# An attention and expert kernel: the setup in another order, the last batch's rows in the key stack, unread products on TensorE

## The chip, the cores and the metric

The kernel runs on one core of one Trainium2 chip. The metric is the device time of one execution in microseconds. TensorE multiplies, VectorE, ScalarE and GpSimd work on elements, and SP, ScalarE and GpSimd issue DMAs.

## What is computed

One transformer layer with adaptive normalisation: 8 batches of 512 tokens of width 256, attention over a local window and over 64 pooled latents with gates for both, a residual, a second normalisation, and a layer of 16 experts, each of which takes at most 320 of the tokens that are routed to it. `ga`, `gb` and the scales and shifts come from a small product of `L0_c` with `L0_wmod`, called the modulation here.

```python
mod = (_silu(L0_c) @ L0_wmod).reshape(L0_c.shape[0], 6, 1, -1)
sa, ca, ga, sb, cb, gb = (mod[:, i] for i in range(6))
ga = (2 * (ga >= 0) - 1) * jnp.maximum(jnp.abs(ga), 0.25)   # gb alike
h = _layernorm(x) * (1 + ca) + sa
x = x + ga * attention(h)      # local window of 64 + latents, gated, @ w_out
h = _layernorm(x) * (1 + cb) + sb
# softmax gate, best expert of 16, first 320 tokens of each expert
y = combine(relu(dispatch(h) @ w1) @ w2)
x = x + gb * y
```

## The kernel before

There are two blocks of code with a barrier between them: attention with routing, then the experts. Each engine's program is written out by hand in its own function, and engines meet only at semaphores, so an instruction that waits holds all that stands behind it on its engine.

**Steps and slots.** The attention block is a software pipeline of steps: "pro" (the setup), "first" (step 0), six of kind "mid", "last", and "epi". A step has 17 slots, and in each slot an engine first runs its `head` function and then the jobs of the table `SLOT_JOBS`. In step s the scores and the softmax of batch s run (`scores_k`, `weigh_values`), beside the projections of batch s+1 (jobs T, Q, K, V) and the output part of batch s-1 (OT, WO, H, LG, LOC). Job T turns the normalised rows; WO is the product with `w_out`, H turns the second normalised rows, LG makes the gate's logits, LOC the place of each token in its expert. In "epi" only the output part of the last batch is left, and each of its steps waits for the one before.

**Key and query stacks.** Q and K are split into three bf16 parts each. VectorE and GpSimd make the parts (`part_rest`, `third_part`, the last subtraction on GpSimd), and SP copies them by 24 DMAs per batch into two stacks, `q_stack` and `k_stack`, one pair per parity (`fill_stack`, line 1324): four groups of six, q and k of the first 8 heads, then of the last 8. `scores_q` (lines 615 and 619) multiplies stack by stack for the row maxima, and VectorE reduces them (`take_max`, line 1035). The maxima are turned by TensorE, copied to `mx_t` (line 1053) and sent by SP beside the query stack (`max_beside_q`, line 1314); `scores_k` (line 652) reads them there, for heads 0 to 7 from slot 0 and for heads 8 to 15 from slot 8.

**Setup.** SP loads inputs and weights in the order of its `prelude`; the modulation's matrix `wmod` lies in the still unused second query stack. TensorE makes 4 of the 12 chunks of the modulation at once, since the first normalisation needs them, and the other 8 at the end of "pro", behind the scores of heads 0 to 10 (line 248). VectorE turns these into gates in step 0 (`mod_gates`), TensorE transposes them (`mod_o`), ScalarE copies them out of the bank `PV`, and VectorE blanks `PV` (line 1189) before it takes weighted values. `set_blanks` on VectorE writes constants and casts masks (lines 1135 to 1151).

**Zeros.** The rows for the experts, `xs_d` in DRAM, are cleared by 20 DMAs of 515 KB from ScalarE's queue (`zero_slots`, line 187): four in slot 8 of "pro", and one in each of slots 5, 6, 7 and 9 to 13 of steps 0 and 1. GpSimd scatters the routed rows over them from step 1 on (line 1249).

**Passage.** The tile `rows` holds a batch's second normalised rows and its residual, and is the source of the scatter. SP loads the residual and the batch's modulation rows `mod_bc` into their tiles only once the scatter of the batch before has read them (line 1386):

```python
sp.wait_ge(scattered.sem, scattered.at(b - 1, NT))
sp.dma_start(x1[:, :, :], xv[b]).then_inc(xres_in.sem, 16)
```

In "epi" the two halves of the latents are added by VectorE and GpSimd (line 436); on GpSimd that stands behind the scatter of batch 6.

**Experts.** For each expert the rows are loaded and transposed (line 1509), multiplied with `w1` and `w2` in three products of split halves each (line 1516), and scattered to the output.

## Time and profile before

| | |
|---|---|
| median of 3 runs | 768.4 us (768.17 to 768.66) |
| the profiled execution | 769.4 us, span 767.7 us |
| TensorE busy | 662.1 us, 86% |
| VectorE busy | 538.0 us, 70% |
| ScalarE, GpSimd busy | 414.2 us and 346.9 us |
| mean granted TensorE clock | 0.927 |
| moved by DMA | 122.56 MB, 160 GB/s |

The span runs from the first to the last instruction; the profiled execution's own time is 1.7 us longer. Setup takes up to about 60 us, steps 0 and 1 follow, then steps of about 50 us each, the passage from 464 to 502 us, and the experts. In a timeline row, `[4.50 <-DMA k_stack<-parts]` says that the engine was idle for 4.50 us and what released it. Matmuls are pipelined: the price of one in a row of them is the distance of the starts. PEclk is the granted clock as a share of 2.4 GHz.

### The profile page before, as it was taken

To read this page: it belongs to the slowest core of one execution; us is meant where nothing else is said; L and a number is where in the kernel's file an instruction comes from. 1 tells how busy PE (TensorE), PEld (TensorE's weight loads), DVE (VectorE), ACT (ScalarE), POOL (GpSimd) and SP (SyncE) were. 2 spreads that over 40 slices of the span, in tenths; PEclk is the share of its full clock that TensorE was granted. 3 is DMA by queue.
4 is the path that set the end of the run, shared out by engine and by line. 5 is a ranking of instruction groups with operands and counts; after the bars stand their busy time and mean duration, and the time that the engine had idled before them with its cause. 6 is when DMAs were issued, how large, how long until landed. Compare 5 with 4: busy or idle time off the path is not lost. (4 is left out here: it accounts for less than half of the span.)

```text
span 767.7 us, 22569 instructions
## 1 busy us (share of the span) xinstructions
PE 662.1 (86%) x8943; PEld 575.6 (75%) x8943; DVE 538.0 (70%) x1475; ACT 414.2 (54%) x864; POOL 346.9 (45%) x354
## 2 busy tenths in 40 slices
PE   4676899899899899898998695369999999999995
PEld 3555677677778677686777564269999999999994
DVE  6835487778988889889877364286677756776662
ACT  3304666556766667666665561064556546564550
POOL 3201124334335354343453243224757766677756
PEclk9857899889999999999999778579999999999998
DMA  7751984935435356163361237175676766666411
GB/s 210 204 129 47 232 213 130 277 112 174 138 122 150 93 176 172 60 188 111 129 187 57 88 117 238 56 229 188 214 232 190 237 198 221 208 212 212 144 45 47
DMA packets 99050, 122.56 MB, mean 160 GB/s; under 512 B 8973, under 2 KB 87912, under 8 KB 98962
## 3 DMA queue, kind: packets, MB, share of 16 engines
q1 hardware_dynamic: 79186, 92.88, 41.4%
q0 software_dynamic: 6656, 17.89, 6.3%
q10 hardware_dynamic: 13120, 10.55, 5.2%
q8 instruction: 64, 1.05, 0.6%
q14 instruction: 24, 0.20, 0.1%
HBM read 64.31 MB, written 28.45 MB: 121 GB/s over the span
## 5 line engine op out<-in xcount | busy, mean ns | idle before, releaser
L831 ACT ACTIVATE p_t<-bank 128x512 f32<-128x512 f32 x128 | 76.3, 596 | 92.9 <-PE bank L652 92.7
L1632 DVE SCALAR_TENSOR_TENSOR h_l<-bank,h_h 128x320 fp32r<-128x320 f32 x128 | 62.4, 488 | 72.4 <-ACT h_h L1593 68.7
L1223 POOL TENSOR_TENSOR parts<-rest,parts 128x512 bf16<-128x512 f32 x32 | 37.2, 1164 | 109.3 <-DVE parts L893 109.3
L1035 DVE TENSOR_REDUCE nmx<-bank 128x4 f32<-128x384 f32 x128 | 66.6, 549 | 23.6 <-PE bank L619 23.1
L1516 PE MATMUL bank<-h_h,w_h 128*128 128x320 f32 x256 | 80.5, 314 | 1.9 <-DVE h_l L1632 0.7
L1516 PE MATMUL bank<-xt_h,w_h 128*128 128x320 f32 x256 | 79.9, 312 | 1.5 <-DVE xt_l L1627 1.5
L1516 PE MATMUL bank<-xt_h,w_l 128*128 128x320 f32 x256 | 79.6, 311 | 0.0
L1516 PE MATMUL bank<-xt_l,w_h 128*128 128x320 f32 x256 | 79.6, 311 | 0.0
L1516 PE MATMUL bank<-h_l,w_h 128*128 128x320 f32 x256 | 79.1, 309 | 0.0
L1516 PE MATMUL bank<-h_h,w_l 128*128 128x320 f32 x256 | 79.1, 309 | 0.0
L794 ACT ACTIVATE bank<-mask_k 128x512 f32<-128x512 bf16 x126 | 75.6, 600 | 0.7
L1593 ACT ACTIVATE h_h<-bank 128x320 fp32r<-128x320 f32 x128 | 56.1, 438 | 30.8 <-PE bank L1516 30.8
L615 PE MATMUL bank<-mask_q,ident_b 128*32 128x384 bf16 x512 | 47.4, 360 | 25.5 <-DVE nmx L1035 16.7
L1688 POOL DMA_INDIRECT gb<-mod_rows,gate_row x48 | 59.5, 1240 | 17.7 <-issue 17.4
L652 PE MATMUL bank<-q_stack_or_weights,k_stack 99*128 99x64 bf16 x1024 | 54.0, 198 | 8.1 <-issue 3.5
L1601 ACT ACTIVATE y_t<-bank 128x320 f32<-128x320 f32 x32 | 14.0, 438 | 83.2 <-PE bank L1516 83.2
L652 PEld LDWEIGHTS bank<-q_stack_or_weights,k_stack 99*128 99x128 bf16 x1024 | 41.0, 101 | 20.8 <-issue 6.0
L1693 POOL DMA_INDIRECT out_rows<-y_s,token x48 | 47.4, 988 | 18.6 <-issue 18.6
L1235 POOL TENSOR_TENSOR sr<-sr,rstat 128x128 f32<-128x128 f32 (+3 forms) x32 | 23.1, 723 | 67.2 <-DVE rstat L929 67.2
L1516 PEld LDWEIGHTS bank<-h_h,w_h 128*128 128x128 f32 x256 | 48.0, 188 | 5.5 <-issue 5.5
L619 PEld LDWEIGHTS bank<-k_stack,q_stack_or_weights 96*32 96x32 bf16 x2048 | 40.8, 102 | 13.4 <-issue 6.8
L1516 PEld LDWEIGHTS bank<-xt_h,w_h 128*128 128x128 f32 x256 | 48.6, 190 | 1.9 <-DVE xt_l L1627 1.9
(240 smaller groups left out, 1905.7 us busy)
## 6 DMA issues: line engine op xcount, KB each, us to landing
q_stack_or_weights<-in_L_ffn_w SPq DMA_DIRECT2D x32, 1024.0 KB, 7.4
q_stack_or_weights<-parts SPq DMA_DIRECT2D x96, 128.0 KB
k_stack<-parts SPq DMA_DIRECT2D x96, 128.0 KB
expert_in<-zero ACTq DMA_DIRECT2D x20, 515.0 KB
residual<-expert_in SPq DMA_DIRECT2D x16, 259.0 KB
xin<-in_L_attn_x SPq DMA_DIRECT2D x8, 512.0 KB, 6.1
rows<-in_L_attn_x SPq DMA_DIRECT2D x8, 512.0 KB, 3.6
out_rows<-rows SPq DMA_DIRECT2D x8, 512.0 KB, 4.0
```

The source lines that it names most:

```text
L615: mm(r[QB * a:QB * a + QB, 0:NT * SEEN], ident_b[:, QB * a:QB * a + QB], mask_q[:, :, :], start=True, stop=False, skip_group_check=True)
L619: last = mm(r[QB * a:QB * a + QB, t * SEEN:(t + 1) * SEEN], q_st[p][0:KS_ROWS, h, w * QB:(w + 1) * QB], k_st[p][0:KS_ROWS, h * S + w * QB: ...
L652: last = mm(r[:, w * W:(w + 1) * W], k_st[p][:, h * S + w * W:h * S + w * W + 2 * W], q_st[p][:, h, w * W:(w + 1) * W], start=False, stop= ...
L794: nc.scalar.activation(S2[h % 2][:, :], mask_k[:, :, :], ACT.Copy).then_inc(s2_masked.sem, 1)
L831: nc.scalar.activation(p_t[slot % NPT][:, :], S2[slot % 2][:, :], ACT.Exp).then_inc(exp_ready.sem, 1)
L1035: v.tensor_reduce(nmx[:, :, h], S1[n % 2][:, 0:NT * SEEN].rearrange("p (t j) -> p t j", t=NT), AX_X, ALU.max, negate=True).then_inc(s1_fre ...
L1223: g.tensor_tensor(parts[m][:, 2, :], rest[m % 2][:, :], parts[m][:, 1, :], ALU.subtract).then_inc(p3_ready.sem, 1)
L1516: last = mm(dst, l, r, start=(n == 0), stop=(n == len(terms) - 1))
L1593: nc.scalar.activation(h_h[:, m, :], UP[m % NU][:, 0:CAP], ACT.Relu).then_inc(hh_ready.sem, 1)
L1632: v.scalar_tensor_tensor(h_l[:, m, :], UP[m % NU][:, 0:CAP], 0.0, h_h[:, m, :].bitcast(F32), ALU.max, ALU.subtract).then_inc(h_split.sem, 1)
L1688: g.indirect_dma_start(gb[p][0:n, i, :], None, mod_d.rearrange("b r d -> (b r) d"), bass.IndirectOffsetOnAxis(gate_row[p][0:n, i:i + 1], 0 ...
L1693: g.indirect_dma_start(out.rearrange("b s d -> (b s) d"), bass.IndirectOffsetOnAxis(token[p][0:SR[i], i:i + 1], 0), y_s[p][0:SR[i], i, :], ...
```

## The change

It has three parts. **Setup:** `wmod`'s first part is loaded ahead of `wq`; the last 8 modulation chunks are made in two halves, one before the first scores and one before head 8; `set_blanks` gives its blanks and casts to GpSimd; gates, their transposition, copy and the blanking of `PV` stand one or two slots earlier; a projection waits for each half of the split rows by itself; the zeros go out as 3 in slot 1 of "pro", then in slots 8 to 15 of step 0 and slots 0 to 2 and 8 to 13 of step 1. **Passage:** the last batch's rows and modulation rows lie in `k_stack0`, which is free in step "last"; SP loads them in slot 2 of that step, and VectorE adds both halves of the latents in "epi". **Unread products:** `keep_busy` and three plain loops put products on TensorE whose result nobody reads, 8 and 7 in the setup, 8, 22, 5 and 34 in "epi", and 8 at the experts' start.

```diff
-            ZERO_AT = (5, 6, 7, 9, 10, 11, 12, 13)
+            ZERO_AT = [(0, i) for i in range(8, 16)] + [(1, i) for i in (0, 1, 2, 8, 9, 10, 11, 12, 13)]
...
-            h2, x1 = rows[:, :, 0:D], rows[:, :, ROW_X:ROW_X + D]
+            last_rows = k_s[0][:, 0:2 * NT * ROW].bitcast(F32).rearrange("p (t c) -> p t c", t=NT)
+            last_mod_bc = k_s[0][:, 2 * NT * ROW:2 * NT * ROW + 2 * 3 * D].bitcast(F32).rearrange("p (r d) -> p r d", r=3)
+            def rows_of_batch(b):
+                return last_rows if b == B - 1 else rows
...
-                        pe.wait_ge(hTl_ready.sem, hTl_ready.at(b, KD))
-                        mm3(r[:, :], halves(hi, lo, c0, P), halves(hT_h, hT_l, 0, S)).then_inc(ring_full, 1)
+                        mm3(r[:, :], halves(hi, lo, c0, P), halves(hT_h, hT_l, 0, S),
+                            lambda k: pe.wait_ge(hTl_ready.sem, hTl_ready.at(b, k + 1))).then_inc(ring_full, 1)
...
                         last.then_inc(sem("cond_turned"), 1)
+                        for _ in range(8):
+                            mm(S1[1][:, 0:P], ident[:, :], ident[:, :], start=True, stop=True)
                         pe.wait_ge(sem("silu_ready"), 1)
...
+                    def keep_busy(n):
+                        for _ in range(n):
+                            mm(S1[0][:, :], ident_b[:, :], mask_k[:, :, :], start=True, stop=True)
                     def head(kind, s, c, slot):
+                        if kind == "epi" and slot in IDLE:
+                            keep_busy(IDLE[slot])
...
-                        if kind == "first" and slot == 2:
+                        if kind == "first" and slot == 0:
                             pe.wait_ge(sem("mod_o_ready"), 3)
...
+                        if kind == "pro" and slot == 1:
+                            for _ in range(7):
+                                mm(S1[1][:, 0:P], ident[:, :], ident[:, :], start=True, stop=True)
...
+                            pe.wait_ge(wm_in[1], 16)
+                            for chunk in range(4, 8):
+                                modulation(PV, chunk)
                             for at in range(17):
+                                if at == 15:
+                                    for chunk in range(8, 12):
+                                        last = modulation(PV, chunk)
+                                    last.then_inc(sem("mod_rest"), 1)
                                 s1_jobs(0, 0, S1_NEXT.get(at, []))
-                            pe.wait_ge(wm_in[1], 16)
-                            for chunk in range(4, 12):
-                                last = modulation(PV, chunk)
-                            last.then_inc(sem("mod_rest"), 1)
+                    IDLE = {0: 8, 7: 22, 13: 5, 16: 34}
...
-                        if kind == "pro" and slot == 8:
+                        if kind == "pro" and slot == 1:
                             act.wait_ge(sem("zero_set"), 1)
-                            zero_slots(nc.scalar, range(4))
+                            zero_slots(nc.scalar, range(3))
...
                     def job_WO(job, b, p, j):
-                        dve.wait_ge(modbc_in.sem, modbc_in.at(b, 1))
+                        if b == B - 1:
+                            dve.wait_ge(last_mod_in, 16)
+                        else:
+                            dve.wait_ge(modbc_in.sem, modbc_in.at(b, 1))
...
+                            if kind == "epi":
+                                add_latent(dve, v, s - 1, 1)
...
-                        if kind == "first" and slot == 1:
+                        if kind == "first" and slot == 0:
                             mod_gates()
-                        if kind == "first" and slot == 3:
+                        if kind == "first" and slot == 2:
                             dve.wait_ge(sem("mod_rows_ready"), 1)
                             v.memset(PV[:, :], 0.0).then_inc(pv_blank, 1)
...
+                        g.tensor_copy(ident_b[:, :], ident[:, :]).then_inc(blanks, 1)
+                        g.tensor_copy(tri[:, :], tri_f).then_inc(blanks, 1)
...
+                        g.memset(sr[:, :, :, :], 0.0).then_inc(blanks, 1)
...
+                        sp.dma_start(wmod_f[:, :, 0:2 * D], rows_of(wmod)[:, :, 0:2 * D]).then_inc(wm_in[0], 16)
                         sp.dma_start(wq_f, rows_of(wq)).then_inc(wq_in, 16)
-                        sp.dma_start(wmod_f[:, :, 0:2 * D], rows_of(wmod)[:, :, 0:2 * D]).then_inc(wm_in[0], 16)
...
+                            if slot == 2 and kind == "last":
+                                sp.wait_ge(s2_full.sem, s2_full.at(b, H))
+                                sp.dma_start(x1_of(B - 1), xv[B - 1]).then_inc(last_x_in, 16)
+                                sp.dma_start(last_mod_bc, mod_d[B - 1, 0:3, :].unsqueeze(0).to_broadcast([P, 3, D])).then_inc(last_mod_in, 16)
-                            if slot == 0:
+                            if slot == 0 and kind != "epi":
...
+                    for _ in range(8):
+                        mm(YA[0][:, 0:P], ident[:, :], ident[:, :], start=True, stop=True)
                     transpose_rows(0, 0, 0)
```

Order on TensorE at the end of "pro" and the start of step 0, before (line 248 is a modulation product, 615 and 619 are scores of a head for the maxima, 648 opens the scores that the softmax reads):

```order
L469 MATMUL bank1<-ident_b,mx_parts0 128x128 x4
L615 MATMUL bank0<-mask_q,ident_b 32x384 x4
L619 MATMUL bank0<-k_stack0,q_stack_or_weights0 32x96 x16
L615 MATMUL bank1<-mask_q,ident_b 32x384 x4
L619 MATMUL bank1<-k_stack0,q_stack_or_weights0 32x96 x16
L248 MATMUL bank4<-c_t,q_stack_or_weights1 128x8 x16
L615 MATMUL bank0<-mask_q,ident_b 32x384 x4
```

and after the change, at the first place, ahead of the scores of head 0 (637 and 641 are the scores' lines now):

```order
L532 MATMUL bank7<-hbar,wgk_s 128x64 x2
L538 MATMUL bank5<-wgv_s,hbar 128x128 x2
L248 MATMUL bank4<-c_t,q_stack_or_weights1 128x8 x8
L637 MATMUL bank0<-mask_q,ident_b 32x384 x4
L641 MATMUL bank0<-k_stack0_or_last_rows,q_stack_or_weights0 32x96 x16
```

The second place on TensorE after the change, between the scores of head 7 and those of head 8:

```order
L637 MATMUL bank1<-mask_q,ident_b 32x384 x4
L641 MATMUL bank1<-k_stack0_or_last_rows,q_stack_or_weights0 32x96 x16
L248 MATMUL bank4<-c_t,q_stack_or_weights1 128x8 x8
L637 MATMUL bank0<-mask_q,ident_b 32x384 x4
L641 MATMUL bank0<-k_stack0_or_last_rows,q_stack_or_weights0 32x96 x16
L489 MATMUL bank1<-ident_b,mx_parts0 128x128 x4
```

The sixteen modulation products in a row have become two rows of eight, the second one still ahead of the turned maxima.

Order on TensorE through the passage, before:

```order
L469 MATMUL bank<-ident,pv_s 128x128 x4
L469 MATMUL bank<-ident,o 128x128 x8
L574 MATMUL bank<-wout_s,d_t 128x256 x8
L469 MATMUL bank<-ident,rows 128x128 x8
L587 MATMUL bank<-gate_t,d_t 128x16 x8
L594 MATMUL bank<-onehots_behind_zeros,tri 128x64
L596 MATMUL bank<-onehots_behind_zeros,ones_b 128x64 x3
L597 MATMUL bank<-seen,ones_b 128x64
```

and after, where line 710 is an unread product:

```order
L489 MATMUL bank<-ident,pv_s 128x128 x4
L710 MATMUL bank<-mask_k,ident_b 128x512 x8
L489 MATMUL bank<-ident,o 128x128 x8
L596 MATMUL bank<-wout_s,d_t 128x256 x8
L710 MATMUL bank<-mask_k,ident_b 128x512 x22
L489 MATMUL bank<-ident,k_stack_or_last_rows 128x128 x8
L609 MATMUL bank<-gate_t,d_t 128x16 x8
L710 MATMUL bank<-mask_k,ident_b 128x512 x5
L616 MATMUL bank<-onehots_behind_zeros,tri 128x64
L618 MATMUL bank<-onehots_behind_zeros,ones_b 128x64 x3
L619 MATMUL bank<-seen,ones_b 128x64
L710 MATMUL bank<-mask_k,ident_b 128x512 x34
```

Each of the four groups of unread products stands ahead of an instruction that waits for VectorE, GpSimd or the block's end, and the rows turned by H now lie in the key stack's tile.

Order on ScalarE's queue early in the setup, before (746 is the first of the three parts of Q and K):

```order
L807 ACTIVATE wv_h<-o 128x576
L809 ACTIVATE wg_h<-p_t 128x256
L746 ACTIVATE parts<-bank 128x512 x4
L818 ACTIVATE mask_q<-pr_t 128x384
L819 ACTIVATE mask_k<-pr_t 128x512
```

The same place on ScalarE's queue after the change:

```order
L845 ACTIVATE wv_h<-o 128x576
L847 ACTIVATE wg_h<-p_t 128x256
L187 DMA expert_in<-zero 640x1x206 x3
L784 ACTIVATE parts<-bank 128x512 x4
L855 ACTIVATE mask_q<-pr_t 128x384
```

Three blocks of zeros stand ahead of the parts now; before, four stood some twenty instructions later, behind the values of the first batch.

## Rows read from the trace of the kernel before

**Rows 1.** Timeline of TensorE, setup: start us, duration us, line, operation [idle <-releaser].

```profile
35.61 0.51 PE L615 MATMUL bank<-mask_q,ident_b 128*32 128x384 bf16 x4 [4.50 <-DMA k_stack<-parts]
...
48.12 0.51 PE L615 MATMUL bank<-mask_q,ident_b 128*32 128x384 bf16 x4 [4.01 <-DMA k_stack<-parts]
...
51.01 7.00 PE L248 MATMUL bank<-c_t,q_stack_or_weights 128*128 128x8 f32 x32
...
60.19 1.65 PE L469 MATMUL bank<-ident,xin 128*128 128x128 f32 x8
```

**Rows 2.** Timeline of SP's DMA issues in the setup; the duration is the issue's.

```profile
23.48 3.91 SPq L1324 DMA_DIRECT2D q_stack_or_weights<-parts  x6
...
31.43 9.02 SPq L1324 DMA_DIRECT2D q_stack_or_weights<-parts  x6
...
49.98 2.13 SPq L1314 DMA_DIRECT2D q_stack_or_weights<-mx_t  x3
```

**Rows 3.** Timeline of ScalarE's DMA issues in the setup.

```profile
30.96 4.03 ACTq L187 DMA_DIRECT2D expert_in<-zero  x3
```

**Rows 4.** Timeline of VectorE and of GpSimd in the setup.

```profile
21.77 0.43 DVE L893 CAST parts<-rest 128x512 bf16<-128x512 f32 x1
...
22.89 0.85 DVE L893 CAST parts<-rest 128x512 bf16<-128x512 f32 x1
...
22.29 1.17 POOL L1223 TENSOR_TENSOR parts<-rest,parts 128x512 bf16<-128x512 f32 x1 [11.16 <-DVE parts L893]
```

**Rows 5.** Stretches: length, busy PE PEld DVE ACT POOL, PEclk, DMA share, GB/s.

```profile
90.00:110.00 20.00, 18.06 (x442) 13.27 (x446) 14.57 (x41) 13.47 (x27) 2.89 (x4) 0.91 0.98 234
481.00:487.50 6.50, 5.54 (x24) 4.98 (x24) 0.89 (x3) 1.19 (x2) 0.00 (x0) 0.50 0.00 0
```

**Rows 6.** Timeline of TensorE, first step.

```profile
59.34 0.61 PE L648 MATMUL bank<-mask_k,ident_b 128*128 128x512 bf16 x1
59.74 0.64 PE L652 MATMUL bank<-q_stack_or_weights,k_stack 99*128 99x64 bf16 x8
...
62.56 0.39 PE L648 MATMUL bank<-mask_k,ident_b 128*128 128x512 bf16 x1
62.79 0.40 PE L652 MATMUL bank<-q_stack_or_weights,k_stack 99*128 99x64 bf16 x8
...
67.81 0.30 PE L469 MATMUL bank<-ident,mod_o 128*64 128x128 f32 x1 [1.61 <-DVE mod_o L1073]
...
75.30 0.80 PE L475 MATMUL bank<-hT_h,wq_h 128*128 128x512 f32 x1 [2.32 <-DVE bank L1189]
...
91.59 0.39 PE L652 MATMUL bank<-q_stack_or_weights,k_stack 99*128 99x64 bf16 x8 [3.47 <-issue]
```

**Rows 7.** Waits of TensorE from 120 to 180 us: total, times, longest.

```profile
PE bank L652 <- DMA q_stack_or_weights<-mx_t: 3.4, 1, 3.4
```

**Rows 8.** Timeline of TensorE, second step: two operations that the passage has too.

```profile
116.45 1.07 PE L469 MATMUL bank<-ident,o 128*128 128x128 f32 x8
...
126.84 3.70 PE L574 MATMUL bank<-wout_s,d_t 128*128 128x256 f32 x16
```

**Rows 9.** Timeline of TensorE, passage from attention to experts.

```profile
467.18 1.62 PE L469 MATMUL bank<-ident,o 128*128 128x128 f32 x8 [3.02 <-POOL o L436]
468.73 4.81 PE L574 MATMUL bank<-wout_s,d_t 128*128 128x256 f32 x16
481.15 1.97 PE L469 MATMUL bank<-ident,rows 128*128 128x128 f32 x8 [7.60 <-DVE rows L990]
483.89 3.57 PE L587 MATMUL bank<-gate_t,d_t 128*128 128x16 f32 x16 [0.78 <-ACT d_t L780]
...
502.62 1.54 PE L1509 MATMUL bank<-ident,xg 128*128 128x128 f32 x6 [13.06 <-DMA xg<-expert_in]
```

**Rows 10.** Timeline of VectorE and of SP in the passage.

```profile
473.77 0.69 DVE L956 TENSOR_TENSOR rows<-bank,mod_bc 128x512 f32<-128x512 f32 x1 [7.76 <-DMA mod_bc<-mod_rows]
...
499.53 0.38 SPq L1461 DMA_DIRECT2D xg<-expert_in  x1
```

More of the change, by code:

```diff
@@ L801, in head @@
                     def head(kind, s, c, slot):
-                        if kind == "first" and slot == 3:
+                        if kind == "first" and slot == 1:
                             act.wait_ge(sem("mod_transposed"), 1)
@@ L1254, in head @@
                             g.drain()
[L1255 removed]
+                        if slot == 0 and kind in ("mid", "last"):
                             add_latent(pool, g, s - 1, 1)
```

86 lines of the change are left out of this document (48 added, 38 removed).

## The prediction

> **What bounds the kernel now.** I read the page first, then the timelines of the places that the change touches, then the stretches. From 502.6 us to the end TensorE runs the experts almost without a break, and nothing of the change lies there but the first microseconds. What can move is when that stage begins. Ahead of it lie the setup (to 60 us), eight steps, and a passage (464 to 502 us) in which one chain runs from engine to engine. In the setup TensorE waits 4.50 us for the first half of the key stack, 4.01 us for the second, and right behind that spends 7.00 us on modulation products that no score needs [rows 1]. The second half is late because SP's third group of six DMAs took 9.02 us where the first took 3.91 [rows 2], while ScalarE's queue was sending four blocks of zeros [rows 3]. In the first step TensorE waits 1.61, 2.32 and 3.47 us [rows 6], in the second 3.4 us for rows of maxima [rows 7]. In the passage it waits 3.02, 7.60 and 13.06 us [rows 9], and half of its products run at the lower clock level: the stretch 481 to 487.5 shows 0.50, which is 1.2 of 2.4 GHz [rows 5].
>
> The sum is made against the profiled execution, 769.4 us (span 767.7 and 1.7 around it), which lies 1.0 above the median of the runs, 768.4. The forecast is the sum less that 1.0.
>
> **The change part by part. Setup.** (a) The modulation's last 8 chunks are cut into 4 and 4 and stand in the two waits for the key stack, so 7.00 us leave the chain [rows 1]. Their source is among the loads at the kernel's start, and the first wait begins only at 31.1 (35.61 less 4.50). Each half is 3.5 us; the first fits under 4.50. The second would fit under 4.01, but (b) shortens that wait, so I charge 0.5: -6.5, between -7.0 and -4.5.
> (b) Three blocks of zeros now go out at about 20 us, ahead of the key stack's fills, and none beside the third group. The third group falls from 9.02 to about 3.9 [rows 2], -5.1. Against that, the three issues stand on ScalarE's queue ahead of the four activations that start the fills: between 0.3 and 4.0 us (the three of [rows 3], which ran beside SP's issues); I take 0.9, since SP issues nothing then. The zeros still in flight cost the first group about 1.0. Together -3.2, between 0 and -5.1.
> (c) With the products gone something else comes last: the maxima. SP begins to send them at 49.98, needs 2.13, and the next transposes stand at 60.19 [rows 1, 2]. Less the 7.00 that is 3.2 us, and the maxima must land in it; their landing lies between 1 and 3.4 (the wait in [rows 7]). The gate steps on VectorE now also stand ahead of those transposes, since TensorE turns `mod_o` in slot 0 and not in slot 2. I add 1.7 for both, between 0 and 3.5.
> (d) The blank writes go from VectorE to GpSimd, which idles 11.16 us before its first third part at 22.29 [rows 4]. GpSimd's prices for them are not in the trace; at its 1.17 us for 512 elements the largest, 2,048 elements, is 4.7 us and all of them about 8, so they fit. Free for VectorE, which then reaches the score maxima before the stack does: priced at nothing, since the second half still comes last; between -1 and +1. A row shows what working side by side costs: a cast on VectorE takes 0.43 us alone and 0.85 while GpSimd runs its 1.17 [rows 4]. The Trainium skill, SBUF — State Buffer, section "SBUF: two separate sides", says that the two engines share one port pair, held for a whole instruction; by that rule a 4.7 us write could hold a VectorE copy behind it and the setup would end up to 4 us later, while by the row it is 0.4.
> (e) The new order of the first loads brings the modulation's first chunk earlier and `wq` later; VectorE needs both before the first transposed rows, so 0, between -1 and +1. The waits by half in the projections and the unread products in slot 1 lie under ScalarE's and VectorE's work on the weights: 0.
> Setup: -6.5 - 3.2 + 1.7 = -8.0.
>
> **First two steps.** The gates and the blanking of the bank come a slot or two earlier, so the waits of 1.61 and 2.32 go. The 3.47 at slot 8 is put down to "issue", but it stands where the second half of the maxima is read; those are queued on SP behind the fills, which begin earlier, and the zeros of slots 5 to 7 are gone. At most 7.4 us [rows 6]; the fills' own rate comes last then, and I take -5.0 (between -2 and -9). The blocks move into slots 8 to 15. From 90 to 110 us, with five of them, the DMA engines were already 0.98 busy at 234 GB/s [rows 5], so eight push something over the step's end: +0.5, between 0 and +3. In the second step nothing is sent in slots 3 to 7 any more, so of the 3.4 us [rows 7] I take -3.0, between 0 and -6 (TensorE comes out of that wait at the lower level, and more goes with it). Steps three on hold no zeros and stay.
>
> **Passage.** The last batch's rows and modulation rows are loaded in the last step into the free key stack 0. VectorE no longer waits for `mod_bc`, which ended its 7.76 us at 473.77 [rows 10]. What is late next is TensorE's own product. The unread products keep it at the upper level; one of them costs 0.23 us there (62.56 to 62.79) and 0.40 at the lower (59.34 to 59.74) [rows 6]. At the upper level the transposes take 1.07 instead of 1.62, the output products 3.70 instead of 4.81 [rows 8, 9]. The first half of these is then ready about 1.3 (transposes and the copy) and 1.85 after 467.18, at 470.3: 3.4 earlier, 3.6 with the second addition on VectorE, which no longer queues behind GpSimd's scatter. The chain up to 481.15 keeps its length. There the transposes (1.97) and the gate logits (3.57) fall to about half, -2.3 after the copies between them. The 22 products (5.1 us) fit before the transposes, the 5 (1.2) under the routing on VectorE, the 34 (7.8) before the block ends 10.0 us later [rows 9, 10]. Passage: -5.9, between -3 and -7. The 0.9 MB come in the last step now instead of on this chain: 0.
> **Experts' start.** Eight more unread products lie under the load of the first rows (499.53 to 502.62). The six transposes fall from 1.54 to 0.8: -0.7. The products behind them are held by VectorE's splits, so between 0 and -1.9.
>
> **Sum:** -8.0 - 5.0 + 0.5 - 3.0 - 5.9 - 0.7 = -22.1. 769.4 - 22.1 = 747.3, and 746.3 as a median.
>
> **The rivals.** *R1, the fills do not come earlier*: the three blocks delay the first group as much as they free the third. Then (b) is 0, the first step keeps its 3.47 (-3.9 left) and the second its 3.4: -4.8 - 3.9 - 5.9 - 0.7 = -15.3, 753.1. For it: the data is the same, and only 3 us separate the zeros from the first fill. Against: the late group was issued 8 us after the first [rows 2].
> *R2, the zeros' backlog is the new wait*: 4.2 MB in slots 8 to 15 and 1.6 MB in the first three of the next step. With the fills of the same 20 us (12 DMAs of 128 KB and the values' copies, 2 MB) 6 MB ask where 4.7 pass at 234 GB/s, 5 to 6 us too much. If the maxima wait for that, +3.5 at the step's end and nothing won in the second: -8.0 - 5.0 + 3.5 - 6.6 = -16.1, 752.3. For it: 0.98 busy [rows 5]. Against: SP's own queue is not behind the zeros. The Trainium skill, DMA: Bandwidth & Descriptors, section "Queues, rings and completion order", says that each DMA engine takes turns between the queues that have work for it. By that rule a fill beside zeros gets half the engine, the third group's 9.02 against 3.91 agrees, and the time would be R2's 752.3.
> *R3, the unread products run at the lower level*: 22 are 8.8 us in a gap of 7.6, and 34 are 13.6, from 490.7 to 504.3, past the block's end at 499.53. The passage is then +4.8 and the start 0: 757.7. Against: TensorE comes into the passage without a long gap.
> *R4, slower: ScalarE is held by its own queue.* Place: the 17 blocks, one per slot. If the next issue must wait until the block before has gone out, at half of 234 GB/s a block (256 rows of 515 floats, 0.53 MB) takes 4.5 us and a slot about 2.2. Price: 2.2 beyond the slot each, 37.4 in all: 768.4 + 15.3 = 783.7. It decides from 1.3 us a block. For it: 1.34 us per issue in [rows 3]. Against: that slowness had SP's issues beside it.
>
> **How the numbers follow.** Forecast 0.47 (740 to 750), R1 0.17, R2 0.2, R3 0.08, R4 0.03, no net effect 0.02, and 0.03 for a gain beyond 740. The range 740 to 758 takes in the forecast and R1 to R3 and leaves out about 0.1 to 0.2. About 0.2% is what a measurement can tell from no change: faster by more 0.95, within 0.02, slower 0.03.
>
> **What would show it.** Right: the transposes of the next batch near 52 us, the third group of fills under 5 us, no wait over 1 us at slot 8 of either early step, VectorE's wait for the output product under 5 us instead of 7.76, gate logits at 1.9 us, a granted clock of 1.00 through the passage. Wrong: a wait for maxima at the start of the second step (R2), late first fills (R1), 0.40 us per unread product (R3), long ScalarE gaps around the zero issues (R4), or a longer third step.

## The result, and the profile after

The changed kernel takes 748.4 us (median of 4 runs, 745.1 to 749.6), beside 768.3 us for the kernel before on the same chip: a ratio of 0.972 (95% interval 0.968 to 0.975). The forecast was 746.3, with a range of 740 to 758. The profiled execution took 749.6 us, its span is 747.8 and its mean granted clock 0.951.

Both kernels were profiled a second time in later runs. In the table the span is cut where TensorE turns the first rows of the next batch, where it begins slot 8 of step 0, where it last turns weighted values ahead of the passage, and where it first turns an expert's rows.

| stage, us | before | again | after | again | forecast of the change |
|---|---|---|---|---|---|
| setup | 60.19 | 60.00 | 50.98 | 51.18 | -8.0 |
| step 0 up to slot 8 | 31.40 | 32.79 | 26.35 | 23.95 | -5.0 |
| step 0 from slot 8 | 22.29 | 23.90 | 24.94 | 26.65 | +0.5 |
| step 1 | 56.91 | 54.41 | 51.57 | 49.77 | -3.0 |
| steps 2 to 5 | 199.10 | 200.11 | 199.27 | 200.34 | 0 |
| step 6 and the last | 93.68 | 95.23 | 95.16 | 93.35 | 0 |
| passage | 39.05 | 38.81 | 33.70 | 35.36 | -5.9 |
| experts to the end | 265.08 | 265.55 | 265.83 | 264.10 | -0.7 |

Between the first profiles the stages add up to -9.21 - 5.05 + 2.65 - 5.34 + 0.17 + 1.48 - 5.35 + 0.75 = -19.90, the difference of the spans. The second pair shows that a stage of one profile is uncertain by one to two and a half microseconds. Step 0 is more uncertain still: in the experiments below the same code takes from 50.6 to 55.6 us for it.

TensorE's timeline after, through the setup and step 0 (start, duration, instruction, idle time before it and what ended it). It answers to [rows 1], [rows 6] and [rows 7]:

```profile
31.63 1.85 PE L248 MATMUL bank<-c_t,q_stack_or_weights 128*128 128x8 f32 x16
36.17 0.35 PE L637 MATMUL bank<-mask_q,ident_b 128*32 128x384 bf16 x4 [2.70 <-DMA k_stack_or_last_rows<-parts]
...
41.34 1.95 PE L248 MATMUL bank<-c_t,q_stack_or_weights 128*128 128x8 f32 x16
43.62 0.51 PE L637 MATMUL bank<-mask_q,ident_b 128*32 128x384 bf16 x4 [0.34 <-issue]
...
49.03 0.59 PE L670 MATMUL bank<-mask_k,ident_b 128*128 128x512 bf16 x1 [0.94 <-DMA q_stack_or_weights<-mx_t]
...
50.77 0.42 PE L489 MATMUL bank<-ident,mod_o 128*64 128x128 f32 x1 [0.73 <-DVE mod_o L1114]
50.98 1.91 PE L489 MATMUL bank<-ident,xin 128*128 128x128 f32 x8
...
77.33 0.51 PE L674 MATMUL bank<-q_stack_or_weights,k_stack_or_last_rows 99*128 99x64 bf16 x8 [3.95 <-issue]
...
99.99 0.63 PE L489 MATMUL bank<-ident,pv_s 128*128 128x128 f32 x4 [1.18 <-ACT pv_s L863]
102.02 0.41 PE L674 MATMUL bank<-q_stack_or_weights,k_stack 99*128 99x64 bf16 x8 [0.62 <-DMA q_stack_or_weights<-mx_t]
```

Each modulation half takes 1.9 us, at the upper level (granted clock 1.00), where the whole took 7.00 at the lower (0.50). Head 8 starts at 43.62 instead of 48.12, and the next batch is turned at 50.98 instead of 60.19. The wait at slot 8 of step 0 has not gone: 3.95 us where 3.47 stood. At that step's end there are two new waits, 1.18 us for ScalarE's copy of the values and 0.62 us for maxima. The second stands at the first scores of step 1, which run ahead of the turn and so count to step 0 in the table; it is the sign that the prediction named for R2.

SP's timeline after answers to [rows 2]:

```profile
24.17 4.69 SPq L1368 DMA_DIRECT2D q_stack_or_weights<-parts  x6
...
32.79 3.82 SPq L1368 DMA_DIRECT2D q_stack_or_weights<-parts  x6
...
45.48 2.13 SPq L1358 DMA_DIRECT2D q_stack_or_weights<-mx_t  x3
```

The third group takes 3.82 us instead of 9.02. The first starts 0.7 us later and takes 0.8 us longer.

The passage after, VectorE's and TensorE's timelines, for [rows 9] and [rows 10]:

```profile
452.80 3.69 PE L596 MATMUL bank<-wout_s,d_t 128*128 128x256 f32 x16 [0.34 <-ACT d_t L818]
454.81 0.69 DVE L996 TENSOR_TENSOR k_stack_or_last_rows<-bank,k_stack_or_last_rows 128x512 f32<-128x512 f32 x1 [3.49 <-PE bank L596]
456.33 4.91 PE L710 MATMUL bank<-mask_k,ident_b 128*128 128x512 bf16 x22
462.18 1.45 PE L489 MATMUL bank<-ident,k_stack_or_last_rows 128*128 128x128 f32 x8 [0.94 <-DVE k_stack_or_last_rows L1030]
464.41 1.93 PE L609 MATMUL bank<-gate_t,d_t 128*128 128x16 f32 x16 [0.78 <-ACT d_t L818]
...
468.25 8.36 PE L710 MATMUL bank<-mask_k,ident_b 128*128 128x512 bf16 x34
481.97 0.87 PE L1557 MATMUL bank<-ident,xg 128*128 128x128 f32 x6 [1.57 <-DMA xg<-expert_in]
```

VectorE now waits 3.49 us for TensorE's product, not 7.76 us for `mod_bc`. The logits take 1.93 us instead of 3.57, and one unread product 4.91 / 22 = 0.22 us.

### The profile page after: what moved, and what is told of

Same layout as the page of the kernel before. It is cut to its first block and busy times, and to the rows that moved or that the text cites. A ratio compares the mean times of both kernels' runs of the same rounds, so it can differ in the third digit from the quotient of the medians.

```text
span 747.8 us, 22799 instructions
## 1 busy us (share of the span) xinstructions
PE 676.6 (90%) x9058; PEld 580.7 (78%) x9058; DVE 534.6 (71%) x1464; ACT 413.4 (55%) x864; POOL 349.4 (47%) x365
## 5 line engine op out<-in xcount | busy, mean ns | idle before, releaser
L868 ACT ACTIVATE p_t<-bank 128x512 f32<-128x512 f32 x128 | 76.2, 596 | 78.3 <-PE bank L674 78.1
L1564 PEld LDWEIGHTS bank<-xt_h,w_l 128*128 128x128 f32 x256 | 49.2, 192 | 0.0
L1564 PEld LDWEIGHTS bank<-xt_l,w_h 128*128 128x128 f32 x256 | 49.1, 192 | 0.0
L1564 PEld LDWEIGHTS bank<-h_h,w_l 128*128 128x128 f32 x256 | 48.1, 188 | 0.0
```

The source lines that it names most:

```text
L868: nc.scalar.activation(p_t[slot % NPT][:, :], S2[slot % 2][:, :], ACT.Exp).then_inc(exp_ready.sem, 1)
L1564: last = mm(dst, l, r, start=(n == 0), stop=(n == len(terms) - 1))
```

## The experiments

The chips differ: the kernel before took 772 to 777 us in these runs. So times are compared as ratios to the kernel before on the same chip, and stages by the profiles: steps 2 to 5, which no run touches, take 199.1 to 200.5 us in all of them.

| run | ratio (95%) | setup | steps 0 and 1 together | passage | experts |
|---|---|---|---|---|---|
| the changed kernel | 0.972 (0.968 to 0.975) | 51.0 | 102.9 | 33.7 | 265.8 |
| after_again | 0.970 (0.967 to 0.974) | 51.2 | 100.4 | 35.4 | 264.1 |
| before_again | 1.002 (0.998 to 1.005) | 60.0 | 111.1 | 38.8 | 265.6 |
| mod_at_end | 0.978 (0.973 to 0.983) | 58.5 | 103.4 | 33.5 | 266.3 |
| zeros_beside_fills | 0.976 (0.974 to 0.979) | 56.5 | 103.0 | 33.8 | 263.9 |
| zeros_old_slots | 0.969 (0.964 to 0.975) | 51.7 | 102.5 | 33.4 | 264.5 |
| gates_late | 0.972 (0.965 to 0.978) | 49.7 | 104.8 | 33.8 | 263.9 |
| gates_late_zeros_old | 0.979 (0.971 to 0.987) | 50.1 | 111.5 | 34.0 | 263.9 |
| zeros_early | 0.966 (0.962 to 0.969) | 51.8 | 99.2 | 33.4 | 266.3 |
| no_passage_unread | 0.970 (0.965 to 0.976) | 52.6 | 105.7 | 37.7 | 263.9 |
| rows_shared | 0.978 (0.974 to 0.983) | 52.8 | 105.6 | 39.7 | 264.5 |
| filled | 0.967 (0.960 to 0.974) | 52.1 | 101.3 | 34.5 | 263.4 |
| early_start | 0.964 (0.960 to 0.968) | 52.6 | 99.4 | 35.2 | 263.4 |

**The two kernels again.**

> The kernel before, unchanged, profiled a second time on the chip that also runs the changed kernel beside it, since the kernels run so far there show a first step of 50.6 to 55.6 us and a second of 50.0 to 51.9 with the same zeros as before. Theory (the first two steps are set by the code: gates, blanking, blocks of zeros): they take 53.7 and 56.9 us again, within 1 us, the setup 60.2 and the passage 39.1. Rival (the second step's 56.9 us was a slow turn of the DMA transfers in that one execution): the second step comes out between 50 and 53 us here, and the 5.3 us that the changed kernel seemed to win there are not due to the change.

> The changed kernel, unchanged, profiled a second time as the measure for the other runs of this chip. Theory: transposes of the next batch at 51 to 53 us, first step 51 to 55.6 (its end waits for rows of maxima behind the zeros, 0.6 to 1.9 us), second step 50 to 52, passage 33.7, and a time within 1% of 748. Rival (the stage times of the first profile were peculiar to that execution): any of these stages off by more than 2 us.

For the kernel before, the two steps missed the expected 1 us: step 0 took 53.7 and 56.7 us and step 1 56.9 and 54.4, though together 110.6 and 111.1. The rival fell too: step 1 lies above 50 to 53 both times, and the wait for maxima in it came again, 3.29 us. For the changed kernel, steps 0 and 1 came out 0.4 and 0.2 us under the expected ranges, and the passage at 35.4 instead of 33.7. The cause of the last is one row of TensorE's timeline:

```profile
461.38 3.56 PE L609 MATMUL bank<-gate_t,d_t 128*128 128x16 f32 x16 [0.78 <-ACT d_t L818]
```

The logits ran at the lower level (0.50) in this execution, behind the same two gaps of 0.94 and 0.78 us as in the first profile, where they took 1.93. Of the ten profiles here whose passage has both the loads and the unread products, all with gaps of 0.94 or 0.95 and 0.78 us, eight show 1.93 to 2.15 us and a passage of 33.4 to 34.5, and two show 3.56 and 3.57 and a passage of 35.4 and 35.2.

**Setup: modulation and zeros.** The first run puts the eight chunks back behind the scores, the second the zeros back among the fills.

```diff
-                            pe.wait_ge(wm_in[1], 16)
-                            for chunk in range(4, 8):
-                                modulation(PV, chunk)
...
+                            pe.wait_ge(wm_in[1], 16)
+                            for chunk in range(4, 12):
+                                last = modulation(PV, chunk)
```

> The modulation's last 8 chunks stand in one piece behind the last score products of the setup again, and not in the two waits for the key stack. Theory (in the waits they are free): the transposes of the next batch, at 51.0 us in the changed kernel, come 4.5 to 7.0 us later, and so does the end: 753 to 755. Rival (the chunks would lie under the landing of the maxima and VectorE's gate steps, which come last there anyway): 2 to 3 us later, 751.

```diff
-                        if kind == "pro" and slot == 1:
+                        if kind == "pro" and slot == 8:
                             act.wait_ge(sem("zero_set"), 1)
-                            zero_slots(nc.scalar, range(3))
+                            zero_slots(nc.scalar, range(4))
```

> The setup's zeros go back to where they were: four blocks on ScalarE's queue in the middle of the key stack's fills, not three ahead of them; the other 16 stay where the change puts them. Theory (the zeros beside it made the third group of fills slow): that group takes 8 to 9 us instead of 3.8, the second half of the stack lands 3.5 to 4.5 us later, the next transposes stand at 55 to 56 us and the end 3.5 to 4.5 us later, the first group winning back some 0.7. Rival (the three blocks delay the first group as much as they free the third, so the place decides nothing): transposes within 1 us of those of the changed kernel on this chip.

With the chunks at the end the next batch is turned at 58.5 us, 5.8 to 7.6 later than in the five profiles that share the changed kernel's code up to there (51.0 to 52.8). TensorE's timeline of that run shows the price, at the lower level as before:

```profile
47.24 7.00 PE L248 MATMUL bank<-c_t,q_stack_or_weights 128*128 128x8 f32 x32
```

With the zeros among the fills (SP's and TensorE's timelines) the third group is slow again, TensorE waits 4.25 us where it opens the scores of head 8 on the second half of the stack, and the setup ends at 56.5 us, 5.3 later than in the changed kernel on that chip and 3.7 to 5.5 later than in the five profiles, where 3.5 to 4.5 were expected:

```profile
31.17 8.90 SPq L1368 DMA_DIRECT2D q_stack_or_weights<-parts  x6
...
49.14 0.51 PE L637 MATMUL bank<-mask_q,ident_b 128*32 128x384 bf16 x4 [4.25 <-issue]
```

Both theories hold, both rivals fall. The first group starts 1.4 us earlier than in the changed kernel (22.74 us), but the first scores gain nothing by it: 37.4 us, and 35.2 to 38.1 in the five profiles. Of the whole times, 0.978 and 0.976, the second has an interval clear of the changed kernel's two; the first overlaps them a little.

**Steps 0 and 1: zeros or gates.**

```diff
-ZERO_AT = [(0, i) for i in range(8, 16)] + [(1, i) for i in (0, 1, 2, 8, 9, 10, 11, 12, 13)]
+ZERO_AT = [(0, i) for i in (5, 6, 7, 9, 10, 11, 12, 13)] + [(1, i) for i in (5, 6, 7, 9, 10, 11, 12, 13, 14)]
```

> The 17 blocks of zeros of the first two steps go back to slots 5 to 7 and 9 to 13 (and 14 in the second step); the three ahead of the key stack's fills stay there. Theory (blocks in slots 5 to 7 delayed the second half of the maxima in both steps): slot 8 of the first step comes 2 to 5 us later than 26.4 us after the transposes, the rest of that step is 2 to 3 us shorter again since slots 14 to 15 are free, and the second step goes from 51.6 back to about 56: 752 to 756 us. Rival (the gain of the two steps is from the gates and the blanking a slot or two earlier): the first step within 1 us, the second within 1.5: 748 to 750.

The theory fell: the two steps together take 102.5 us, the changed kernel's time. Only traces are left of it in TensorE's timeline, a wait of 1.18 us for maxima in step 1, and one of 6.34 us at slot 8 of step 0, which all the same begins 26.6 us after the turn, as in the changed kernel (24.0 to 27.1 in four profiles):

```profile
78.32 0.58 PE L674 MATMUL bank<-q_stack_or_weights,k_stack_or_last_rows 99*128 99x64 bf16 x8 [6.34 <-issue]
...
127.16 0.41 PE L674 MATMUL bank<-q_stack_or_weights,k_stack 99*128 99x64 bf16 x8 [1.18 <-DMA q_stack_or_weights<-mx_t]
```

So the gates were tried, alone and with these zeros:

```diff
-                        if kind == "first" and slot == 0:
+                        if kind == "first" and slot == 2:
                             pe.wait_ge(sem("mod_o_ready"), 3)
...
-                        if kind == "first" and slot == 1:
+                        if kind == "first" and slot == 3:
                             act.wait_ge(sem("mod_transposed"), 1)
...
-                        if kind == "first" and slot == 0:
+                        if kind == "first" and slot == 1:
                             mod_gates()
...
-                        if kind == "first" and slot == 2:
+                        if kind == "first" and slot == 3:
                             dve.wait_ge(sem("mod_rows_ready"), 1)
```

> The gate steps on VectorE, the turning of the gates on TensorE, their copy on ScalarE and the blanking of the values' bank go back to the slots they had (1, 2, 3, 3 instead of 0, 0, 1, 2); zeros and all else as in the changed kernel. Since putting the zeros of the first two steps back into their old slots left these two steps together at 102.5 us (changed kernel 102.9 and 100.4, before 110.6 and 111.1), the theory is now that the order of the gates made the first step shorter: the waits of 1.6 and 2.3 us come back, slot 8 stands at 29 to 31 us after the next transposes instead of 24 to 26.4, those transposes come 0.7 to 1.2 us earlier, and the time is 2 to 4 us longer. The second step stays at 50 to 52. Rival (the two waits only stand ahead of the wait at slot 8, which shrinks by as much): the time within 1 us of the changed kernel.

> Both undone: the gates late, and the 17 blocks of zeros in their old slots 5 to 7 and 9 to 14. Theory (with the gates late, SP's first fills come late enough to fall among the zeros of slots 5 to 7, so only both together make the loss): first step 53 to 56 us, with 2.5 to 3.5 us of issue for the first rows of maxima where the changed kernel has 2.1; first two steps together 107 to 111, and 4 to 8 us more in all than the changed kernel. Rival (each counts for itself, and the zeros' slots for nothing): the same as with the gates alone late, within 1.5 us. Second rival (neither is the cause, but another part of the change): the two steps together stay at 100 to 103.

With the gates alone late, their two waits are back (1.10 and 2.32 us), the setup ends 1.3 us or more earlier, and slot 8 stands at 28.4 us after the turn with no wait in front of it. Counted from the kernel's start that is 78.1 us, within the 75.1 to 79.9 of the four profiles with the changed kernel's code up to there. The time is the changed kernel's: the two waits and the wait at slot 8 stand in each other's place. With both undone the two steps take 111.5 us again. The loss is in step 1, 55.9 us against 49.8 to 51.6; step 0 takes 55.6, as long as the longest of the same four profiles, and its slot 8 begins at 78.8 us, again without a wait. The whole time, 0.979, has an interval that overlaps the changed kernel's, so the loss is read from the stages. TensorE's timeline of that run, in steps 0 and 1:

```profile
65.95 0.50 PE L497 MATMUL bank<-hT_h,wq_h 128*128 128x512 f32 x1 [2.32 <-DVE bank L1221]
...
78.81 0.41 PE L674 MATMUL bank<-q_stack_or_weights,k_stack_or_last_rows 99*128 99x64 bf16 x8
...
133.36 0.41 PE L674 MATMUL bank<-q_stack_or_weights,k_stack 99*128 99x64 bf16 x8 [4.06 <-DMA q_stack_or_weights<-mx_t]
```

So neither edit is worth much alone; each is enough to avoid the loss in step 1. With old zeros the wait for maxima at its slot 8 was 3.38, 3.29 and 4.06 us with late gates, 1.18 with early ones, and none of the profiles with the new slots has such a wait there. Why early gates in step 0 shorten a wait in step 1 stays open; SP starts to send these maxima 18.8 us after the turn there instead of 19.6 to 20.4, and well ahead of the third block at 20.7, but that this decides it was not tried. Up to slot 8 of step 0 neither edit shows: the kernel before begins it at 91.6 and 92.8 us, all runs with the changed setup order and zeros ahead of the fills, both edits in or out, at 75.1 to 79.9. What beyond the shorter setup brings it forward was not found. The length of SP's sends is no sign of zeros: 3.18 us in gates_late too, where no block is near.

```diff
-ZERO_AT = [(0, i) for i in range(8, 16)] + [(1, i) for i in (0, 1, 2, 8, 9, 10, 11, 12, 13)]
+ZERO_AT = [(0, i) for i in (0, 1, 2, 8, 9, 10, 11, 12)] + [(1, i) for i in (0, 1, 2, 8, 9, 10, 11, 12, 13)]
```

> Three blocks of zeros of the first step go from slots 13 to 15 into slots 0 to 2, where the DMA engines were at 0.17 of their time; slots 13 to 15 are left free of them. Theory (the backlog of slots 8 to 15 delays the rows of maxima at the step's end, and holds ScalarE's queue once for 2.8 us ahead of the values' copy): the stretch from slot 8 to the next transposes falls from 24.9 to about 22.3, the wait for maxima at the start of the second step goes, and the kernel is 1.5 to 3 us faster. Rival (in slots 0 to 2 the blocks cost as much: 0.55 us of ScalarE's queue each ahead of the activations on which the transposes' copies hang, and the first fills slower): the same within 1 us. Second rival (they only meet the next fills there): 1 to 3 us slower, seen at slot 8.

The theory holds in its mechanism: from slot 8 to the end step 0 takes 23.5 us (24.9 and 26.7 in the changed kernel, 22.3 expected), without a wait for maxima. The other runs bear it out. The six profiles with early gates and zeros up to slot 15 all have that wait, 0.62 to 1.97 us, and take 24.9 to 29.3 us; filled and early_start, with these zeros, have none and take 24.7 and 23.2. The late blocks are not enough for the wait by themselves, as gates_late has them and no wait. In the whole time the gain, 0.966 beside 0.970, is within the intervals. The last 8 us of step 0 by windows (busy time and instructions of TensorE, its weight load, VectorE, ScalarE and GpSimd; granted clock, DMA share, GB/s), first the changed kernel, then zeros_early:

```profile
94.27:102.27 8.00, 6.20 (x173) 4.70 (x171) 3.95 (x10) 2.15 (x4) 0.62 (x1) 1.00 1.02 206
```

```profile
93.00:101.00 8.00, 7.70 (x210) 5.70 (x209) 5.56 (x18) 4.54 (x9) 0.25 (x1) 1.00 0.23 59
```

In the changed kernel the DMA engines are full to the end of the step (share 1.02), and TensorE, VectorE and ScalarE are less busy beside it.

**The passage.** First the unread products out, then the loads back.

```diff
-                    IDLE = {0: 8, 7: 22, 13: 5, 16: 34}
+                    IDLE = {}
```

> The changed kernel without the 69 unread products of the passage (8, 22, 5 and 34); the 8 at the experts' start and those in the setup stay. Theory (the products hold TensorE at the upper level, and the loads of the last batch's rows alone bring the rest): the transposes of the attention output go from 1.09 to about 1.6 us and the first half of the output products from 1.9 to 2.4, the later transposes and the gate logits from 1.45 and 1.93 to about 2.0 and 3.6: 1.0 + 2.3 = 3.3 us longer from the last step's end to the experts' first transposes, about 751.6 us in all. Rival (TensorE comes into the passage at the upper level and stays there by itself): within 0.5 us of the changed kernel. Second rival (the products stand in the way of the chain): 0.5 to 2 us faster.

```diff
             def rows_of_batch(b):
-                return last_rows if b == B - 1 else rows
+                return rows
...
             def mod_of(b):
-                return last_mod_bc if b == B - 1 else mod_bc
+                return mod_bc
...
-                            if slot == 2 and kind == "last":
-                                sp.wait_ge(s2_full.sem, s2_full.at(b, H))
-                                sp.dma_start(x1_of(B - 1), xv[B - 1]).then_inc(last_x_in, 16)
...
-                            if slot == 0 and kind != "epi":
+                            if slot == 0:
```

> The last batch's rows and modulation rows go through the shared buffers again, so they are loaded in the passage, behind the scatter of the batch before; the unread products and the second addition on VectorE stay. Theory (the load of the modulation rows came last before the output product on VectorE): that product starts 3.4 to 3.7 us later than in the changed kernel, where it stands 6.5 us after the last step's transposes, and the time is about 752. Rival (with TensorE at the upper level it is no longer the load that comes last): less than 1 us. Second rival (the longer wait outlasts the 22 unread products, and TensorE falls to the lower level behind it): 5 to 6 us, 754.

Rows of no_passage_unread and then of rows_shared, TensorE and VectorE:

```profile
457.09 5.32 PE L596 MATMUL bank<-wout_s,d_t 128*128 128x256 f32 x16 [0.34 <-ACT d_t L818]
460.71 0.69 DVE L996 TENSOR_TENSOR k_stack_or_last_rows<-bank,k_stack_or_last_rows 128x512 f32<-128x512 f32 x1 [5.12 <-PE bank L596]
468.09 1.97 PE L489 MATMUL bank<-ident,k_stack_or_last_rows 128*128 128x128 f32 x8 [5.69 <-DVE k_stack_or_last_rows L1030]
470.84 3.57 PE L609 MATMUL bank<-gate_t,d_t 128*128 128x16 f32 x16 [0.78 <-ACT d_t L818]
```

```profile
460.74 0.69 DVE L990 TENSOR_TENSOR rows<-bank,mod_bc 128x512 f32<-128x512 f32 x1 [7.38 <-DMA mod_bc<-mod_rows]
468.12 1.92 PE L486 MATMUL bank<-ident,rows 128*128 128x128 f32 x8 [4.83 <-DVE rows L1024]
470.82 3.57 PE L606 MATMUL bank<-gate_t,d_t 128*128 128x16 f32 x16 [0.78 <-ACT d_t L815]
```

VectorE's product starts 10.20 us after the last step's turn before, 8.16 with the loads alone, 10.43 with the unread products alone and 6.54 with both. The passage takes 39.05, 37.7, 39.7 and 33.7 us: the loads alone win 1.35, the products alone nothing, both 5.35. Without the products the output product runs at the lower level and comes last instead of the load; without the loads the 22 products run out 4.83 us too soon, and the rest falls to the lower level (the second rival of rows_shared). The whole time of no_passage_unread, 0.970, does not show its 4 us: that is 0.005 of the time, and the interval is 0.965 to 0.976. So the price of the products is read from the passage alone. The second addition on VectorE stayed in both runs and has no price of its own.

**The experts' start, and fuller gaps.** Both kernels have the zeros of zeros_early and the lines from `IDLE` on; filled has the three calls of `keep_busy` in the setup as well.

```diff
+                            keep_busy(10, S2[1])
                             for at in range(17):
...
+                            if kind == "first" and slot == 0:
+                                keep_busy(4, S2[1])
                             if slot < H:
                                 scores_k(s, c, slot)
...
+                            keep_busy(3, S2[1])
                             pe.wait_ge(sem("mod_o_ready"), 3)
...
-                    IDLE = {0: 8, 7: 22, 13: 5, 16: 34}
+                    IDLE = {0: 8, 7: 22, 13: 5, 16: 41}
...
-                    for _ in range(8):
+                    for _ in range(13):
                         mm(YA[0][:, 0:P], ident[:, :], ident[:, :], start=True, stop=True)
                     transpose_rows(0, 0, 0)
+                    for _ in range(5):
+                        mm(YA[0][:, 0:P], ident[:, :], ident[:, :], start=True, stop=True)
```

> The changed kernel with the three blocks of zeros in slots 0 to 2 instead of 13 to 15, and with more unread products: 10 behind the modulation's first half in the setup, 4 ahead of the first score products and 3 ahead of the turning of the gates, 41 instead of 34 ahead of the block's end, 13 instead of 8 at the experts' start and 5 behind the first transposes there. The stages are read apart. Theory (TensorE fell to the lower level behind these gaps, and products in them hold it): in the setup the first four score jobs run at 0.35 instead of 0.51 us and the first projections behind the transposes at 0.40 instead of 0.63, transposes 0 to 1 us and slot 8 of the first step 1 to 3 us earlier; at the experts' start the first 24 products take 0.31 instead of 0.47, and the time from the first transposes to the end falls from 265.8 to 263 to 264.5. In all 741 to 744. Rival (the lower level comes whatever stands in the gaps, and the added products stand in the way): both stages the same or 0.5 to 1.5 longer, 746 to 748.

> The changed kernel with the three blocks of zeros in slots 0 to 2 of the first step instead of 13 to 15, and with the fuller unread products at the experts' start alone (41, 13 and 5 instead of 34, 8 and none); the added ones of the setup, which held the upper level through the first scores and won nothing since the second half of the key stack then came last, are left out. Theory (the wait for maxima at the end of the first step goes, and the experts' first products run at the upper level): first and second step together 99 to 101 us, 263.4 us from the experts' first transposes to the end, a ratio to the kernel before of 0.962 to 0.966. Rival (what the experts' start wins is lost in the scatter of the DMA transfers in the first step): 0.966 to 0.970, as the changed kernel.

In the setup of filled nothing is won, 52.1 us beside 51.0 to 52.8, as the rival had it, but not for the rival's reason. The scores of heads 0 to 7 do run at 0.35 us, and the turn at 1.04 instead of 1.91, but the key stack comes last, and the projections behind are at 0.63 us again. Rows of TensorE in filled:

```profile
41.16 0.35 PE L637 MATMUL bank<-mask_q,ident_b 128*32 128x384 bf16 x4
...
44.85 0.51 PE L637 MATMUL bank<-mask_q,ident_b 128*32 128x384 bf16 x4 [1.30 <-issue]
...
52.13 1.04 PE L489 MATMUL bank<-ident,xin 128*128 128x128 f32 x8
```

At the experts both runs take the expected time, 263.4 us, with a granted clock of 1.00 in the first 12 us. That is 2.4 us less than in the changed kernel's first profile, but only 0.4 to 0.7 less than in five profiles with the eight products alone (263.9 to 264.1), whose first products came up to the upper level as well. Whether the added products hold the level or both executions would have had it, two profiles cannot tell. The first 12 us by windows, the changed kernel and then early_start:

```profile
482.00:494.00 12.00, 10.55 (x53) 10.32 (x54) 8.40 (x17) 7.40 (x17) 1.35 (x2) 0.72 0.84 269
```

```profile
479.50:491.50 12.00, 10.94 (x75) 10.20 (x75) 10.29 (x25) 9.60 (x22) 3.05 (x3) 1.00 0.91 285
```

With zeros early and the start filled, early_start has the lowest ratio here, 745.1 us and 0.964 (0.960 to 0.968). Its interval lies just below that of the changed kernel's first measurement, overlaps that of the second a little, and does not tell it from zeros_early (0.966).

## Why the prediction was right or wrong

**Setup, -8.0, measured -9.2 and -8.8.** The steps hold. (a) The chunks were priced at -6.5; putting them back costs 5.8 to 7.6. Each half was priced at 3.5 us and took 1.9, so that both fitted. (b) The zeros were priced at -3.2 and are worth more, 3.7 to 5.5 when they go back; the terms against it, 0.9 and 1.0, measured 1.2 to 1.6 (the first group's start in the five profiles, against 22.74 us with the zeros back) and 0.0 to 0.8 (its length, 3.92 to 4.72 us, against 3.91 before). The Trainium skill, DMA: Bandwidth & Descriptors, section "Queues, rings and completion order", has each DMA engine take turns between queues with work. SP's issue of the third group, 8.90 us beside zeros and 3.82 without them, agrees; the transfers themselves were not timed. (c) From head 8 to the turn it takes 43.62 to 50.98, 7.36 us, where 12.07 - 7.00 = 5.07 were needed: +2.3, not +1.7. (d) No cost of the blanks shows; the largest took GpSimd 1.80 us, not the estimated 4.7. GpSimd's and VectorE's timelines after:

```profile
13.74 1.80 POOL L1343 MEMSET sr<- 128x2048 f32 x1
```

```profile
13.99 0.69 DVE L912 TENSOR_TENSOR hT_l<-hT,hT_h 128x512 fp32r<-128x512 f32 x1 [1.57 <-ACT hT_h L778]
```

VectorE's subtraction beside it took the 0.69 us that it takes alone. The Trainium skill, SBUF — State Buffer, section "SBUF: two separate sides", has a VectorE operation with two SBUF inputs held only by a GpSimd operation that reads SBUF. This pair agrees, since a blank write reads none. The VectorE copy that I weighed does not stand beside the large blank in this trace, so its hold was not tried.

**First step to slot 8, -5.0, measured -5.05 and -8.8 with a wrong reason.** The step that failed is that the 3.47 us at slot 8 go with the zeros of slots 5 to 7. They stayed, 3.95. The waits of 1.61 and 2.32 did go, to 0.73 and none, but with the gates late again slot 8 begins no later than before that (78.1 us), and with both edits undone at 78.8, without its wait. So, counted from the kernel's start, neither of the two edits that the forecast named brings slot 8 forward beyond the scatter, and that the size of the term came out is luck. Where the gain beyond the setup's comes from stays open.

**The zeros' overhang, +0.5, measured +2.65 and +2.75.** This term was mis-sized, although the bound of 3 held it. Its mechanism was R2's: a DMA share of 1.02 to the step's end and maxima that land late. In no_passage_unread, with the same code there, the part from slot 8 took 29.3 us. Three blocks moved to slots 0 to 2 bring it to 23.2 to 24.7 us, where the kernel before took 22.3 and 23.9.

**Second step, -3.0, measured -5.3 and -4.6.** The new slots are enough for it, as forecast (gates_late, 50.7 us), but not needed: with the old slots and early gates step 1 takes 51.9. The term was under-sized: the wait of 3.38 is gone, and with it the stretch at the lower level behind it, which I had named and not priced.

**Passage, -5.9, measured -5.35 and -3.45.** The product came 3.66 us earlier (3.4 to 3.6 forecast) and transposes and logits were 2.2 us shorter (2.3 forecast). The miss is the clock of 1.00 through the passage: its mean was 0.95 and 0.87, and in the second profile the logits took 3.56. The forecast worked out its 3.4 with both parts in place; the loads bring 2.0 of it alone, and the rest needs the unread products.

**Experts' start, -0.7, measured +0.75 and -1.45.** The six turns fell from 1.54 to 0.87, as forecast, in the first profile, and to 1.36 in the second. What failed is that nothing else moves: in the first profile TensorE then ran 21 of its first products at 0.47 us where the kernel before ran 9 (the others take 0.31, and the starts lie 0.27 and 0.15 apart): 12 times 0.12 is +1.4, and less the 0.67 that is the +0.75. Over all profiles this stage varies from 263.4 to 266.3.

**The rivals.** R1 fell with the third group of fills. R2 was half right, late maxima between step 0 and step 1, and wrong that step 1 wins nothing. R3 fell, 0.22 us per product. R4 did not decide, yet one place shows it. ScalarE's timeline after:

```profile
99.25 0.60 ACT L863 ACTIVATE pv_s<-bank 128x512 f32<-128x512 f32 x1 [2.84 <-remote]
99.25 0.54 ACTq L187 DMA_DIRECT2D expert_in<-zero  x1
```

ScalarE stands idle for 2.84 us until the ninth block behind slot 8, that of step 1's slot 0, is issued; TensorE waits 1.18 us for the copy that starts at the same moment. At the other blocks the issue took 0.54 to 1.03 us. That the queue held ScalarE is read from the two rows standing together and was not tried by itself. The second profile of the same kernel has no such row; rows_shared has one, 2.38 us at the same block.

## What to carry to other kernels

Price a wait together with the wait that stands behind it: here two edits each removed the loss in step 1, and undoing one cost nothing until both were undone. Work that only keeps TensorE at its upper level paid here where TensorE's own product ended the chain; it won nothing while a load or a stack came last. Bulk writes without a deadline did best here where the DMA share was low, and ahead of, not beside, the transfers that someone waits for. And profile a kernel more than once before a microsecond of one stage is explained.

## What the runs showed that was not expected

The same code took 50.6, 51.3, 55.3 and 55.6 us for step 0 in four executions, with the DMA engines full at its end; steps 2 to 5, without zeros, took 49.8 us each in most of them. The same gaps of 0.94 and 0.78 us left TensorE at the upper level in eight executions and at the lower in two. Slot 8 of step 0 begins at the same time with the gates early or late and the zeros in either place. And unread products alone won 0 and loads alone 1.35 us of the 5.35 that both won together.
